# Quantised FFN rows transposed by DMA inside SBUF instead of by TensorE

### What is the reference?

```python
def act_quant_fake(x):                       # one scale for each row (token)
    scale = 127.0 / jnp.clip(jnp.max(jnp.abs(x), axis=-1, keepdims=True), EPS, None)
    return jnp.clip(jnp.round(x * scale), -128.0, 127.0) / scale

def bitlinear(x, w, b):                      # weight_quant_fake rounds w to -1, 0, 1 times one scale
    return jnp.einsum('btd,hd->bth', act_quant_fake(x), weight_quant_fake(w)) + b

def ffn(x):                                  # dim 1024, hidden 4096
    h = layernorm(x, ln1_w, ln1_b)
    h = jax.nn.gelu(bitlinear(h, w1, b1), approximate=False)
    h = layernorm(h, ln2_w, ln2_b)
    return bitlinear(h, w2, b2)

x = x + _layernorm(attn(_layernorm(x)))      # attn: 16 heads, a decayed recurrent state
x = x + _layernorm(ffn(_layernorm(x)))       # the half that the change touches
```

### What was edited?

The FFN half no longer transposes on TensorE. ScalarE turns VectorE's quantised rows into bf16 in their own layout (plain_x, plain_h, into qxt and qht), and SyncE issues DMA transposes from there into qxfm and qhfm (turn_x, turn_h): one of 128x1024 for the input and four for the hidden values of each chunk. The PSUM of the transposes goes to a second F2 buffer. ffn2 follows two chunks behind ffn1 in place of one, so norm_out is three chunks behind, with a second qhfm and a seventh input buffer. ScalarE's order changes as shown. The core of the diff:

```diff
@@ buffers
-    F2 = pt(p2, "F2", [128, 1024])
-    TP = [pt(p2, "TPa", [128, 1024], F16), pt(p2, "TPb", [128, 1024], F16)]
+    F2 = [pt(p2, "F2a", [128, 1024]), pt(p2, "F2b", [128, 1024])]
-    xq = sb2("xq", [128, 6 * D], F32)
+    xq = sb2("xq", [128, 7 * D], F32)
-    qhfm = sb2("qhfm", [128, HID], BF16)
+    qhfm = [sb2("qhfm0", [128, HID], BF16), sb2("qhfm1", [128, HID], BF16)]
+    qxt = sb2("qxt", [128, D], BF16)
+    qht = sb2("qht", [128, HID], BF16)
-    c2col = sb2("c2col", [128, 2], F32)
+    c2col = sb2("c2col", [128, 4], F32)
@@ SyncE (the DMA queue)
+        def turn_x(c):
+            q.wait_ge(qxt_ready, c + 1)
+            if c >= 2:
+                q.wait_ge(f1_full, 4 * (c - 1))
+            q.dma_start_transpose(qxfm[c % 2][:].rearrange("p (k t) -> p k t", k=8), qxt[:]
+                                  ).then_inc(qxT_in[c % 2], 16)
+
+        def turn_h(c, b):
+            q.wait_ge(qht_ready, 4 * c + b + 1)
+            if c >= 2:
+                q.wait_ge(f2_blk, 4 * (c - 2) + b + 1)
+            q.dma_start_transpose(
+                qhfm[c % 2][:, b * 1024:(b + 1) * 1024].rearrange("p (k t) -> p k t", k=8),
+                qht[:, b * 1024:(b + 1) * 1024]).then_inc(qhT_in[b], 16)
+
+        turn_x(0)
         for c in range(2, 4):
             load_xq(c)
-        for c in range(NTT):
-            q.wait_ge(y_ready, c + 1)
-            q.dma_start(yd[c * CH:(c + 1) * CH, :], xq[:, (c % 6) * D:(c % 6 + 1) * D]
-                        ).then_inc(y_st[c % 6], 16)
+        for c in range(NTT + 3):
+            if 1 <= c <= NTT:
+                for b in range(4):
+                    turn_h(c - 1, b)
+            if c >= 3:
+                d = c - 3
+                q.wait_ge(y_ready, d + 1)
+                q.dma_start(yd[d * CH:(d + 1) * CH, :], xq[:, (d % 7) * D:(d % 7 + 1) * D]
+                            ).then_inc(y_st[d % 7], 16)
             if c + 4 < NTT:
...
                 load_xq(c + 4)
+            if c + 1 < NTT:
+                turn_x(c + 1)
@@ TensorE
-        def transposes(src, n0):
-            if fills >= 2:
-                e.wait_ge(t_out, fills - 1)
-            for i8 in range(8):
-                i = e.transpose(TP[fills % 2][:, i8 * 128:(i8 + 1) * 128],
-                                src[:, n0 + i8 * 128:n0 + (i8 + 1) * 128], identh[:])
-            i.then_inc(t_full, 1)
@@ TensorE, in ffn2(d, b)
-            if b == 0 and d > 0:
-                e.wait_ge(f2_free, d)
+            if b == 0 and d >= 2:
+                e.wait_ge(f2_free, d - 1)
...
-            e.wait_ge(t_out, qh_fill[4 * d + b])
+            e.wait_ge(qhT_in[b], 16 * (d + 1))
@@ TensorE, the loop
-        for c in range(NTT + 1):
-            d = c - 1
+        for c in range(NTT + 2):
             if c < NTT:
-                e.wait_ge(t_out, qx_fill[c])
-                for j in range(3):
+                e.wait_ge(qxT_in[c % 2], 16 * (c // 2 + 1))
+                for j in range(4):
                     ffn1(c, j)
-            for b in range(5):
-                if b < 4 and d >= 0:
-                    e.wait_ge(qh_ready, 2 * d + b // 2 + 1)
-                    transposes(gel[d % 2], b * 1024)
-                    fills += 1
-                if b == 0 and c < NTT:
-                    ffn1(c, 3)
-                if b == 4 and c + 1 < NTT:
-                    e.wait_ge(qx_ready, c + 2)
-                    transposes(h1[(c + 1) % 2], 0)
-                    fills += 1
-                if b >= 1 and d >= 0:
-                    ffn2(d, b - 1)
+            if c >= 2:
+                for b in range(4):
+                    ffn2(c - 2, b)
@@ VectorE, the loop
-        for c in range(NTT + 2):
-            if c >= 2:
-                norm_out_a(c - 2)
-            if c >= 2:
-                norm_out_b(c - 2)
+        for c in range(NTT + 3):
+            if c >= 3:
+                norm_out_a(c - 3)
+                norm_out_b(c - 3)
             if c + 1 < NTT:
                 norm_in_a(c + 1)
-            if c + 1 < NTT:
                 norm_in_b(c + 1)
             if c < NTT:
                 norm_hidden(c)
@@ ScalarE
-        def unload_t(dst, fill):
-            e.wait_ge(t_full, fill)
-            L.done(e.activation(dst, TP[(fill - 1) % 2][:], AF.Identity, bias=mmagic[:]), t_out)
...
+        def plain_h(c, b):
+            e.wait_ge(qh_ready, 2 * c + b // 2 + 1)
+            if c >= 1:
+                e.wait_ge(qhT_in[b], 16 * c)
+            L.done(e.activation(qht[:, b * 1024:(b + 1) * 1024],
+                                gel[c % 2][:, b * 1024:(b + 1) * 1024], AF.Identity,
+                                bias=mmagic[:]), qht_ready)
+
+        def plain_x(c):
+            e.wait_ge(qx_ready, c + 1)
+            if c >= 1:
+                e.wait_ge(qxT_in[(c - 1) % 2], 16 * ((c - 1) // 2 + 1))
+            L.done(e.activation(qxt[:], h1[c % 2][:], AF.Identity, bias=mmagic[:]), qxt_ready)
+
+        plain_x(0)
         for c in range(NTT + 1):
-            d = c - 1
-            for j in range(4):
-                if j >= 2 and d >= 0:
-                    unload_h(d, j - 2)
-                if c < NTT:
-                    gelu(c, j)
-            if d >= 0:
-                unload_h(d, 2)
-                unload_h(d, 3)
-            if c + 1 < NTT:
-                if c >= 1:
-                    e.wait_ge(f1_full, 4 * c)
-                unload_t(qxfm[(c + 1) % 2][:], qx_fill[c + 1])
+            if c >= 1:
+                plain_h(c - 1, 0)
+            if c < NTT:
+                gelu(c, 0)
+            if c >= 1:
+                plain_h(c - 1, 1)
+                plain_h(c - 1, 2)
+            if c < NTT:
+                gelu(c, 1)
+            if c >= 1:
+                plain_h(c - 1, 3)
+            if c < NTT:
+                gelu(c, 2)
+            if c + 1 < NTT:
+                plain_x(c + 1)
+            if c < NTT:
+                gelu(c, 3)
```

More of the change, by code:

```diff
@@ L83, in build_program @@
     identb = sb("identb", [128, 128], BF16)
-    identh = sb("identh", [128, 128], F16)
     ones = sb("ones", [128, 128], F32)
@@ L203, in build_program @@
     w2_in = [sem("w2_in%d" % i) for i in range(4)]
-    xq_in = [sem("xq_in%d" % i) for i in range(6)]
-    y_st = [sem("y_st%d" % i) for i in range(6)]
+    xq_in = [sem("xq_in%d" % i) for i in range(7)]
+    y_st = [sem("y_st%d" % i) for i in range(7)]
+    qxT_in = [sem("qxT_in%d" % i) for i in range(2)]
+    qhT_in = [sem("qhT_in%d" % i) for i in range(4)]
     vec_step = sem("vec_step")
@@ L267, in build_program @@
     f2_blk = sem("f2_blk")
-    t_full = sem("t_full")
     f2_free = sem("f2_free")
@@ L277, in build_program @@
     gsq_done = sem("gsq_done")
-    t_out = sem("t_out")
+    qxt_ready = sem("qxt_ready")
+    qht_ready = sem("qht_ready")
     r1_ready = sem("r1_ready")
@@ L423, in load_xq @@
         def load_xq(c):
-            q.dma_start(xq[:, (c % 6) * D:(c % 6 + 1) * D], x2_d[c * CH:(c + 1) * CH, :]
-                        ).then_inc(xq_in[c % 6], 16)
+            q.dma_start(xq[:, (c % 7) * D:(c % 7 + 1) * D], x2_d[c * CH:(c + 1) * CH, :]
+                        ).then_inc(xq_in[c % 7], 16)
         load_xq(0)
@@ L431, in sync_program @@
             load_w2(j)
+        def turn_x(c):
[12 more added lines that the diff above has]
+        turn_x(0)
         for c in range(2, 4):
             load_xq(c)
-        for c in range(NTT):
-            q.wait_ge(y_ready, c + 1)
-            q.dma_start(yd[c * CH:(c + 1) * CH, :], xq[:, (c % 6) * D:(c % 6 + 1) * D]
-                        ).then_inc(y_st[c % 6], 16)
+        for c in range(NTT + 3):
[7 more added lines that the diff above has]
+                            ).then_inc(y_st[d % 7], 16)
             if c + 4 < NTT:
-                if c >= 2:
-                    q.wait_ge(y_st[(c - 2) % 6], 16 * ((c - 2) // 6 + 1))
+                if c >= 3:
+                    q.wait_ge(y_st[(c - 3) % 7], 16 * ((c - 3) // 7 + 1))
                 load_xq(c + 4)
-        for i in range(6):
-            q.wait_ge(y_st[i], 16 * len(range(i, NTT, 6)))
+            if c + 1 < NTT:
+                turn_x(c + 1)
+        for i in range(7):
+            q.wait_ge(y_st[i], 16 * len(range(i, NTT, 7)))
     def gpsimd_program():
@@ L514, in gpsimd_program @@
         q.dma_start(b1x[:], b1_d.broadcast_to([128, HID])).then_inc(rows_in, 16)
-        for c in range(-1, NTT + 2):
-            if c >= 2:
-                q.wait_ge(v3_ready, c - 1)
+        for c in range(-1, NTT + 3):
+            if c >= 3:
+                q.wait_ge(v3_ready, c - 2)
                 q.tensor_tensor(sm3[:, 1:2], sm3[:, 0:1], mhalf[:], ALU.pow).then_inc(r3_ready, 1)
@@ L704, in tensor_program @@
         e.wait_ge(x2_ready, NTT)
-        fills = 0
-        def transposes(src, n0):
-            if fills >= 2:
-                e.wait_ge(t_out, fills - 1)
-            for i8 in range(8):
-                i = e.transpose(TP[fills % 2][:, i8 * 128:(i8 + 1) * 128],
```

(53 more changed lines are left out.)

### What does the profiler show before the change?

One profiled execution on the slowest core, in us unless ns is written; L12 is line 12 of the kernel. 1 busy time (PEld: TensorE's weight loads), 2 busy tenths in 40 slices (PEclk: granted clock), 3 DMA queues, 4 the chain that ended last, 5 costly groups with the idle time before them and its releaser, 6 DMA issues.

```text
span 2090.4 us, 33652 instructions; the slowest of 8 cores (2076.8 to 2090.4 us)
## 1 busy us (share of the span) xinstructions
PE 1712.2 (82%) x11058; PEld 931.8 (45%) x11058; DVE 1407.8 (67%) x2286; ACT 1075.1 (51%) x1842; POOL 266.6 (13%) x393
## 2 busy tenths in 40 slices
PE   0426888888877777886079999999999999999997
PEld 0224555555544444553034444444444444444443
DVE  3314777777677767775058777777787787787784
ACT  2325666666667767774044444544544544544542
POOL 0001222222222222221000000000000000000000
PEclk9868898888888888997589999999999999999998
DMA  7156777777566666773920110110110110100100
GB/s 238 66 141 193 222 231 225 231 224 226 173 209 205 201 211 181 218 230 121 195 65 21 41 41 21 41 41 21 41 41 21 41 35 27 41 31 31 41 11 31
DMA packets 98874, 241.91 MB, mean 116 GB/s; under 512 B 8720, under 2 KB 50832, under 8 KB 94224
## 3 DMA queue, kind: packets, MB, share of 16 engines
q1 hardware_dynamic: 76480, 160.58, 25.2%
q0 software_dynamic: 22224, 79.18, 13.0%
HBM read 200.93 MB, written 42.47 MB: 116 GB/s over the span
## 4 chain that ended last, share of the span: by engine, by line
PE 60%; DVE 14%; ACT 10%; issue 8%; DMA 6%; DVEq 1%; POOL 1%; SPq 0%; ACTq 0%; POOLq 0%
PE F L745 21%; PE F1a L728 11%; PE F1b L728 11%; PE KO L654 6%; ACT s_wst L1175 2%; DMA s_b1x<-b 2%; PE TPa L711 2%; PE TPb L711 2%; DMA s_xin<-x 2%; PE KO L556 1%; PE F1a L732 1%; PE F1b L732 1%; ACT s_ksq L1155 1%; PE QBa L571 1%; DVE s_Ab L876 1%
## 5 line engine op out<-in xcount | busy, mean ns | idle before, releaser
L745 PE MATMUL F<-s_w2r,s_qhfm 128*128 128x512 fp8e4 x2048 | 464.6, 381 | 0.5 <-ACT s_qhfm L1314 0.5
L745 PEld LDWEIGHTS F<-s_w2r,s_qhfm 128*128 128x128 bf16 x2048 | 195.4, 98 | 214.3 <-issue 3.2
L728 PE MATMUL F1a<-s_w1r,s_qxfm 128*128 128x512 fp8e4 x1024 | 246.1, 384 | 5.0 <-ACT s_qxfm L1314 5.0
L728 PE MATMUL F1b<-s_w1r,s_qxfm 128*128 128x512 fp8e4 x1024 | 242.0, 379 | 0.0
L1324 ACT ACTIVATE s_gel<-F1a,s_c1col 128x1024 f16<-128x1024 f32 x64 | 71.0, 1110 | 197.9 <-PE F1a L732 197.9
L654 PE MATMUL KO<-s_wo,s_Yfm 128*128 128x512 bf16 x512 | 169.1, 504 | 3.7 <-ACT s_Yfm L1240 2.9
L1213 ACT ACTIVATE s_E<-s_E,s_ebias 128x128 f32<-128x128 f32 x512 | 156.2, 388 | 24.9 <-POOL s_E L462 24.7
L728 PEld LDWEIGHTS F1a<-s_w1r,s_qxfm 128*128 128x128 bf16 x1024 | 101.0, 99 | 128.9 <-issue 10.8
L728 PEld LDWEIGHTS F1b<-s_w1r,s_qxfm 128*128 128x128 bf16 x1024 | 98.8, 98 | 113.6
L1025 DVE TENSOR_REDUCE s_sm<-s_gel 128x1 f32<-128x4096 f16 x32 | 141.4, 4420 | 3.5
L1328 ACT ACTIVATE s_junk<-s_gel 128x1024 f16<-128x1024 f16 x128 | 135.3, 1057 | 11.7
(11 more groups left out here) (180 smaller groups left out, 3037.3 us busy)
## 6 DMA issues: line engine op xcount, KB each, us to landing
s_E<-lts SPq DMA_DIRECT2D x32, 1024.0 KB, 7.9
s_wst<-w1T POOLq DMA_DIRECT2D x64, 512.0 KB, 6.8
s_wst<-w2T POOLq DMA_DIRECT2D x64, 512.0 KB, 6.2
s_xin<-x SPq DMA_DIRECT2D x32, 512.0 KB, 6.8
s_Pb<-pts SPq DMA_DIRECT2D x64, 256.0 KB, 8.8
s_xres<-x SPq DMA_DIRECT2D x32, 512.0 KB, 4.5
x2s<-s_xres SPq DMA_DIRECT2D x32, 512.0 KB, 5.5
s_xq<-x2s SPq DMA_DIRECT2D x32, 512.0 KB, 4.1
```

Of the source, the lines that this page charges most:

```text
L728: i = e.matmul(F1[n % 2][:, half * 512:(half + 1) * 512], qxfm[c % 2][:, kc * 128:(kc + 1) * 128], w1r[:, lo:lo + 512], start=(kc == 0), s ...
L745: i = e.matmul(F2[:, eh * 512:(eh + 1) * 512], qhfm[:, kc * 128:(kc + 1) * 128], w2r[:, kc * D + eh * 512:kc * D + (eh + 1) * 512], start= ...
```

### What were the times without the change?

| | before |
|---|---|
| time, median of 3 runs | 2102.37 us (2093.17 to 2110.53) |
| the profiled execution: its time; span of its slowest core | 2092.01 us; 2090.4 us |
| PE busy | 1712.2 us (82%) |
| DVE busy | 1407.8 us (67%) |
| ACT busy | 1075.1 us (51%) |
| POOL busy | 266.6 us (13%) |
| L745, ffn2's matmuls | 464.6 us, x2048 |
| L728, ffn1's matmuls | 246.1 + 242.0 us, x2048 |

### What did the forecast say?

TensorE bounds the FFN half before; after the change VectorE's chain of norms, with ScalarE's copy and last GELU in it, decides. +64 (28 intervals at +2.3), -8 early, +10 fill and drain: +66 us, so 2170 us, between 2125 and 2240.

### What happened to the run time?

Change in run time: +3.5%.

| | before | after |
|---|---|---|
| time, median of 4 runs | 2097.77 us | 2162.09 us |
| ratio, 95% interval | | 1.0347 [1.0307, 1.0388], slower |
| profiled execution, span of the slowest core | 2090.4 us | 2159.1 us |
| PE busy | 1712.2 us (82%) | 1690.2 us (78%) |
| DVE busy | 1407.8 us (67%) | 1406.6 us (65%) |

The kernel before has one run more here than in its table above. An execution in which the cores of one die ran markedly slower, at a lower granted clock, counts in no ratio of this document: one of the kernel with the copy behind the GELU (2205.82 us) and three of the one with two GELUs moved ahead (2181.86 to 2197.73 us).

The account below looks back on a forecast made before the run.

Parts of the forecast that it names:

- VectorE stands close behind: FFN half: VectorE's only large idle time in a chunk is 1.47 us, so its chain of norms takes about 29.8 us.
- TensorE would need 29.1 us: FFN half: without five transpose batches (2.2 us), TensorE needs about 29.1 of a chunk's 31.31 us; at most 70 us saved.
- the prediction's other way: Last GELU not waiting behind the copy: VectorE's 29.8 us bind, kernel ends at about 2068 us; faster by over 1%: 0.07.
- The idle time: VectorE before the hidden norm: idles about 3.8 us a chunk through copy (1.06), GELU and square (2.54) and semaphores.
- The chunk before: Chunk of the kernel before, between hidden norm starts: 31.31 us, against 33.6 after, so +2.3 us over 28 intervals, +64.
- The start-up term: First chunks of the FFN half: two early intervals without an output norm give back about 8 us.
- Filling and draining the deeper pipeline: Both ends of the FFN half: filling and draining, with a transfer's latency at each end, cost about 10 us.
- should mostly hide: Five DMA transfers a chunk have 33 us to land; at over 6.5 us each, one by one, the DMA queue binds instead.

### Why was the prediction right, and where its sum was off?

The prediction was 2170 us, between 2125 and 2240, slower with a chance of 0.86; the measured time is 2162.09 us, ratio 1.0347 [1.0307, 1.0388].

**The main cause.** ScalarE's new program copies the next chunk's input rows (plain_x(c+1)) ahead of this chunk's last GELU (gelu(c, 3)). The copy waits for norm_in(c+1), with which VectorE normalises those rows, and VectorE's next piece, the hidden norm (norm_hidden(c)), waits for that GELU and its square. VectorE therefore stands idle through copy, GELU and square, 3.74 us in every regular chunk, and a chunk takes 33.74 us in place of 31.59. With only these two swapped back, the kernel took 2050.96 us (ratio to before 0.9766 [0.9687, 0.9845]). With only the wait and a copy put into the kernel before, it took 2168.57 us (1.0322 [1.0236, 1.0407]). The cause, the copy with its wait, is shown by taking it away and by adding it alone.

**The step "VectorE stands close behind" held.** VectorE's own work for a chunk, with its short waits for GpSimd, was put at 29.8 us. In four traces a chunk less the idle time ahead of the hidden norm comes out near 30: 31.59 less 1.58 on average before, 33.74 - 3.74 = 30.00 us after the change, 34.10 - 4.11 = 29.99 with the wait added to the kernel before, and 29.92 with the copy behind the GELU, where that idle time is gone. The busy shares over the span, 82% for TensorE and 67% for VectorE, hid how near VectorE was: with the copy behind the GELU it is busy 614.57 of 750 us, waits for GpSimd three times 0.8 us a chunk and for nothing else, and yet sets the pace, since the gaps between its own instructions count too.

**The step "TensorE would need 29.1 us" was a little low, but the gain is there to be had.** The transposes' 2.2 us were taken from 31.31 us a chunk. With the copy behind the GELU a chunk fell from 31.59 to 29.92 us, of which TensorE was busy 29.6 (741.84 of 750 us), and the kernel lands under the time of before. That is the prediction's other way, the last GELU not held up and VectorE's 29.8 us a chunk binding, which was to end at about 2068 us. The change takes work from TensorE, as meant; the order on ScalarE gave back more than that.

**The idle time was well sized.** It was put at 3.8 us (copy 1.06, GELU and square 2.54, semaphores) and measured 3.74; the copy alone took 1.15 us.

**The chunk before was taken too short.** The sum took 31.31 us for a chunk of the kernel before, the mean of all 31 intervals between hidden norms, and the first of them is only 23.3 us long (TensorE had no ffn2 yet and VectorE no output norm). A regular chunk took 31.59 us, so the added time is 2.15 and not 2.3 us. Over 27 regular intervals that is 58.2 us; the prediction had 64 over 28.

**The start-up term had the wrong sign.** Two early intervals without an output norm were to give back 8 us. These two took 30.03 and 30.61 us, 6.0 us more than the first two of the kernel before (54.7 us together), and the first three cost 8.4 us more. The kernel before had a short first interval too, which the sum knew only as its share in the mean of 31.31 us. And in the changed kernel the next chunk's GELUs queue behind the copies of the hidden values, which have to wait for the hidden norm: VectorE idled 6.68 and 6.95 us there. With the first two GELUs moved ahead of those copies, the three intervals took 88.5 us in place of 94.6, while a regular chunk stayed at 33.75 us.

**Filling and draining the deeper pipeline was put at 10 us and cost less.** Up to the first hidden norm nothing was lost (-0.2 us), and from the last one to the end 4.9 us were. The interval before the last hidden norm, where no input norm and no copy stand in the way, gave back 2.6 us. Sizes that were off in opposite directions (64 against 58.2, -8 against +8.4, +10 against +4.7 and -2.6) left the sum at 66 us against 68.7 in the profile: that the total agrees better than its terms is luck.

**The step that a chunk's five transfers "should mostly hide" held.** A transpose landed 3.1 us after its issue, and the copy that stood in its place in one run 2.3 us; that run took 2162.34 us, no less than with the transposes. The page "DMA: Bandwidth & Descriptors" of the Trainium skill, under "Rules for kernel authors", advises to issue a DMA early and wait on its semaphore late, so that its fixed cost overlaps with compute. This trace agrees, with its 3.1 us off the chain: the hidden values have the two chunks of distance to arrive, and the input rows, issued at 1607.44 us in the chunk looked at, arrive while TensorE works on ffn2 until 1616.3.

**What was left open.** Which parts of the gain with the copy behind the GELU come from the removed transposes, the second F2 buffer and the longer distance was not tried apart. Nor was the wait tried without the copy that it stands before.

### What carries over to other kernels?

An engine's program order is a dependence like any other: before an instruction that waits for engine X is put ahead of one that X waits for, write down the ring of waits and add up its pieces, since no later buffer or deeper pipeline can run ahead through it (here a second F2 buffer and two chunks of distance did not). When the fullest engine is relieved, look at the one behind it with its gaps counted in (here 31.6 us a chunk against 30.0), and let copies with slack go behind the work that the next engine is waiting for. When a period is read off two starts, leave the first and the last intervals out.

### What did the runs show of the hardware?

In the changed kernel TensorE's waits cost it more than their length. Its timeline shows this:

```profile
1618.09 1.89 PE L741 MATMUL F1a<-s_w1r,s_qxfm 128*128 128x512 fp8e4 x8
...
1626.52 2.76 PE L741 MATMUL F1a<-s_w1r,s_qxfm 128*128 128x512 fp8e4 x8 [2.45 <-ACT s_gel L1318]
...
1629.50 2.54 PE L741 MATMUL F1a<-s_w1r,s_qxfm 128*128 128x512 fp8e4 x8
```

Eight matmuls that take 1.89 us in a busy stretch took 2.76 and 2.54 us after 2.45 us of idle time, and the granted clock, 1.00 from 1612 to 1626 us, was 0.65 from 1628 to 1632: part of those four us ran at the lower of the clock's two levels (1.2 in place of 2.4 GHz). From 1200 to 2060 us its mean was 0.96 in place of 1.00. Here it cost no time, since TensorE had slack; with the copy behind the GELU, where TensorE is busy 741.84 of 750 us, the clock is back at 1.00.

Issuing a DMA transpose of 128x1024 bf16 held SyncE's queue for 1.22 us, an ordinary copy of the same bytes 0.46, and the DMA engines' share from 1200 to 2030 us was 0.30 with transposes and 0.19 with copies. Neither reached the path here: the kernel took 2162.09 us with the transposes and 2162.34 with the copies.
